# A flamingo layer on one core: order of the first projection chunk, and storing of the last output chunk

### What does this kernel compute?

```python
def proj(x, w, b):                       # 16 heads of 32
    y = x @ w.T + b
qh = proj(layernorm(x), w_q, b_q); kh = proj(ctx, w_k, b_k); vh = proj(ctx, w_v, b_v)
attn = softmax(qh @ kh.T / sqrt(32)); o = (attn @ vh) @ w_o.T + b_o
x = x + tanh(g_xattn) * o
h = fix(layernorm(x) @ w1 + b1)          # fix: round to multiples of 2^-8
h = fix(piecewise_linear_gelu(h))        # 32 cells of 0.25 on [-4, 4]
x = x + tanh(g_ffn) * fix(h @ w2 + b2)   # widths 512 -> 2048 -> 512
```

### Which lines change?

In the first chunk the key bias has a semaphore and a place in the load queue of its own, behind the value weights; the query weights come ahead of the other biases, and the gates behind the inputs of the second chunk. TensorE runs 18 transposes of the identity first. Four key tiles instead of two grow together; six banks are in turn instead of three (three are those that attention uses later); the last value tile is split in two parts (A and B) with transposes between; and the waits for weights and turned x go slice by slice. VectorE's order follows. At the end of the kernel, each of the four output tiles has its own signal (`ended`), its own pass through take, round and residual, and its own store.

```diff
@@ -259,7 +259,8 @@
 PCH = NT
 PNCH = TOK // PCH
 PTILES = 12
-FIRST_VALUES = (("V", 0), ("V", 1), ("T", 0), ("T", 1), ("V", 2), ("T", 2), ("T", 3), ("V", 3))
+FIRST_HALF = (("V", 0), ("V", 1), ("V", 2), ("T", 0), ("T", 1), ("A", 3), ("T", 2), ("T", 3), ("B", 3))
+WARM_UP = 18
 PBANKS = 3
@@ -315,7 +316,9 @@
         w_in = {w: m.sem(f"w_in{w}") for w in (2, 0)}
         wk_in = [m.sem(f"wk_in{k}") for k in range(KD)]
         c0_in = [m.sem(f"c0_in{k}") for k in range(KD)]
+        bk_in = m.sem("bk_in")
         b_in = m.sem("b_in")
+        gates_in = m.sem("gates_in")
         x_in = [m.sem(f"x_in{i}") for i in range(2)]
         c_in = [m.sem(f"c_in{i}") for i in range(2)]
         consts = m.sem("consts")
@@ -335,6 +338,12 @@
         pj_free = lead.pj_free
         k_stored, v_stored, q_stored = lead.k_stored, lead.v_stored, lead.q_stored
 
+        def bank(c, n):
+
+            if isinstance(c, int) and c == 0:
+                return (pj + lead.sm_ps)[n % (BANKS + RING)]
+            return pj[n % BANKS]
+
         x_v = x.rearrange("(c t p) d -> c p t d", p=P, t=TT)
         c_v = ctxT.rearrange("(k p) (c n) -> c p k n", p=P, n=CH)
         feat = lambda d: d.rearrange("(m p) (c n) -> c p m n", p=P, n=CH)
@@ -351,14 +360,14 @@
                 sp.dma_start(w_raw[1][:, k], weights(wkT)[:, k]).then_inc(wk_in[k], DMA)
                 sp.dma_start(ct[:, 0, k], c_v[0][:, k]).then_inc(c0_in[k], DMA)
             sp.dma_start(w_raw[2], weights(wvT)).then_inc(w_in[2], DMA)
+            sp.dma_start(bqk[:, 1], bk).then_inc(bk_in, DMA)
             sp.dma_start(xt[:, 0], x_v[0]).then_inc(x_in[0], DMA)
+            sp.dma_start(w_raw[0], weights(wqT)).then_inc(w_in[0], DMA)
+            sp.dma_start(bv_all[:], bv.partition_broadcast(P)).then_inc(b_in, DMA)
             sp.dma_start(bqk[:, 0], bq).then_inc(b_in, DMA)
-            sp.dma_start(bqk[:, 1], bk).then_inc(b_in, DMA)
-            sp.dma_start(bv_all[:], bv.partition_broadcast(P)).then_inc(b_in, DMA)
-            sp.dma_start(lead.gates[:, 0:1], g_x.partition_broadcast(P)).then_inc(b_in, DMA)
-            sp.dma_start(lead.gates[:, 1:2], g_f.partition_broadcast(P)).then_inc(b_in, DMA)
-            sp.dma_start(w_raw[0], weights(wqT)).then_inc(w_in[0], DMA)
             load(1, 1)
+            sp.dma_start(lead.gates[:, 0:1], g_x.partition_broadcast(P)).then_inc(gates_in, DMA)
+            sp.dma_start(lead.gates[:, 1:2], g_f.partition_broadcast(P)).then_inc(gates_in, DMA)
             sp.sem_inc(c_in[0], DMA)
             sp.sem_inc(k_stored, 2 * DMA)
             sp.sem_inc(v_stored, DMA)
@@ -447,11 +456,13 @@
 
             def high(c, n, dst, bias):
                 act.wait_ge(pj_done, TILES * c + n + 1)
-                nc.scalar.activation(dst, pj[n % BANKS][:], ACT.Identity, bias=bias).then_inc(hi_done, 1)
+                nc.scalar.activation(dst, bank(c, n)[:], ACT.Identity, bias=bias).then_inc(hi_done, 1)
 
             def chunk(i, par, more, first=False):
                 c = 2 * i + par
                 act.wait_ge(k_stored, 2 * DMA * c + 2 * DMA)
+                if first:
+                    act.wait_ge(bk_in, DMA)
                 for n in range(KD):
                     high(c, n, kh[:, n], bqk[:, 1, n:n + 1])
                 if first:
@@ -462,6 +473,8 @@
                     act.wait_ge(pj_done, TILES * c + 8)
                     c_high(i + par, 1 - par)
                 act.wait_ge(q_stored, 2 * DMA * c + 2 * DMA)
+                if first:
+                    act.wait_ge(b_in, 2 * DMA)
                 for n in range(KD):
                     high(c, 8 + n, qh[:, n], bqk[:, 0, n:n + 1])
@@ -472,9 +485,9 @@
                 act.wait_ge(c0_in[k], DMA)
                 nc.scalar.activation(c_hi[:, k], ct[:, 0, k], ACT.Copy).then_inc(c_hi_done, 1)
             w_high(2)
-            act.wait_ge(b_in, 5 * DMA)
             chunk(0, 0, True, first=True)
             chunk(0, 1, True)
+            act.wait_ge(gates_in, 2 * DMA)
             nc.scalar.activation(lead.gates[:], lead.gates[:], ACT.Tanh).then_inc(lead.gate_done, 1)
             with act.Fori(1, NCH // 2 - 1) as i:
                 for par in range(2):
@@ -523,7 +536,7 @@
 
             def low(c, n, nth, dst, hi, bias):
                 dve.wait_ge(hi_done, 8 * c + nth + 1)
-                nc.vector.scalar_tensor_tensor(out=dst, in0=pj[n % BANKS][:], scalar=bias, in1=hi.bitcast(F32),
+                nc.vector.scalar_tensor_tensor(out=dst, in0=bank(c, n)[:], scalar=bias, in1=hi.bitcast(F32),
                                                op0=ALU.add, op1=ALU.subtract).then_inc(pj_free, 1)
 
             def maxima(c, n):
@@ -535,24 +548,28 @@
 
             def add_bv(c, t):
                 dve.wait_ge(pj_done, TILES * c + 4 + t + 1)
-                nc.vector.tensor_tensor(vt[:, t], pj[(4 + t) % BANKS][:], bv_all[:], ALU.add).then_inc(pj_free, 1)
+                nc.vector.tensor_tensor(vt[:, t], bank(c, 4 + t)[:], bv_all[:], ALU.add).then_inc(pj_free, 1)
 
             def first_half():
 
-                for n in range(2):
-                    low(0, n, n, kl[:, n], kh[:, n], bqk[:, 1, n:n + 1])
+                key = lambda n: low(0, n, n, kl[:, n], kh[:, n], bqk[:, 1, n:n + 1])
+                dve.wait_ge(bk_in, DMA)
+                key(0)
                 moments(0, 0)
-                for n in range(2, KD):
-                    low(0, n, n, kl[:, n], kh[:, n], bqk[:, 1, n:n + 1])
+                key(1)
                 normalise(0, 0)
-                w_low(2, 0)
-                for kind, t in FIRST_VALUES:
-                    if kind == "V":
-                        if t == 0:
-                            dve.wait_ge(v_stored, DMA)
-                        add_bv(0, t)
-                    else:
-                        x_low(0, t)
+                key(2)
+                w_low(2, 0, (0, 1))
+                x_low(0, 0)
+                x_low(0, 1)
+                w_low(2, 0, (2, 3))
+                x_low(0, 2)
+                x_low(0, 3)
+                key(3)
+                dve.wait_ge(b_in, 2 * DMA)
+                dve.wait_ge(v_stored, DMA)
+                for t in range(TT):
+                    add_bv(0, t)
 
             def chunk(i, par, more, first=False):
                 c = 2 * i + par
@@ -580,7 +597,6 @@
                 w_low(0, 1, (k,))
                 c_low(0, 0, (k,))
             w_low(1, 2)
-            dve.wait_ge(b_in, 5 * DMA)
             chunk(0, 0, True, first=True)
             chunk(0, 1, True)
             with dve.Fori(1, NCH // 2 - 2) as i:
@@ -596,7 +612,7 @@
             def tile(c, n, products):
                 pe.wait_ge(pj_free, TILES * c + n + 1)
                 for j, (lhsT, rhs) in enumerate(products):
-                    mm = nc.tensor.matmul(pj[n % BANKS][:], lhsT, rhs, start=(j == 0), stop=(j == len(products) - 1))
+                    mm = nc.tensor.matmul(bank(c, n)[:], lhsT, rhs, start=(j == 0), stop=(j == len(products) - 1))
                 mm.then_inc(pj_done, 1)
                 if isinstance(c, int):
                     for i in max_tiles(c, n):
@@ -617,10 +633,13 @@
                 for mt in mts:
                     feature_tile(c, mt, 1, mt, c_hi, c_lo)
 
+            def value_products(t):
+                rows = slice(t * P, (t + 1) * P)
+                return [pr for k in range(KD) for pr in
+                        split3(c_hi[:, k, rows], c_lo[:, k, rows], w_hi[:, 2, k], w_lo[:, 2, k])]
+
             def value_tile(c, t):
-                rows = slice(t * P, (t + 1) * P)
-                tile(c, 4 + t, [pr for k in range(KD) for pr in
-                                split3(c_hi[:, k, rows], c_lo[:, k, rows], w_hi[:, 2, k], w_lo[:, 2, k])])
+                tile(c, 4 + t, value_products(t))
 
             def queries(c):
                 pe.wait_ge(w_lo_done, 3 * KD)
@@ -630,28 +649,51 @@
 
             def first_chunk():
 
-                pe.wait_ge(pj_free, 2)
+                def part(n, products, start, stop):
+                    for j, (lhsT, rhs) in enumerate(products):
+                        mm = nc.tensor.matmul(bank(0, n)[:], lhsT, rhs, start=start and j == 0,
+                                              stop=stop and j == len(products) - 1)
+                    if stop:
+                        mm.then_inc(pj_done, 1)
+
+                def freed(n):
+                    if n >= BANKS + RING:
+                        pe.wait_ge(pj_free, n + 1 - RING)
+
+                for _ in range(WARM_UP):
+                    nc.tensor.transpose(tp[0][:, 0:P], ident[:], ident[:])
                 for k in range(KD):
                     pe.wait_ge(w_lo_done, k + 1)
                     pe.wait_ge(c_lo_done, k + 1)
-                    for mt in range(2):
+                    for mt in range(KD):
                         cols = slice(mt * P, (mt + 1) * P)
-                        products = split3(w_hi[:, 1, k, cols], w_lo[:, 1, k, cols], c_hi[:, k], c_lo[:, k])
```

(66 more changed lines are left out.)

### Where does the old version spend its time?

How to read it: one execution, slowest core, us unless ns; L and a number is a source line. 1 busy time by engine, 2 the same in 40 slices (tenths; PEclk the granted TensorE clock), 3 DMA queues, 4 the chain that set the end, 5 groups by cost and what they waited for, 6 DMA issues and landing times.

```text
span 1888.1 us, 26597 instructions
## 1 busy us (share of the span) xinstructions
PE 1852.3 (98%) x9314; PEld 1234.6 (65%) x9314; DVE 1449.1 (77%) x2510; ACT 1071.4 (57%) x1895; POOL 1080.4 (57%) x429
## 2 busy tenths in 40 slices
PE   7999999999999999999999999999999999999997
PEld 6888886555555555555555444777888888888886
DVE  6456666888888888888888756677797887888986
ACT  4223224666666666666666675656565655655654
POOL 1000004899998999999998885773333333333332
PEclk9999999999999999999999999999999999999999
DMA  7567637743223444443223223992011010110110
GB/s 273 200 244 209 247 134 189 144 85 79 65 66 68 91 91 91 90 85 79 65 65 70 102 85 101 330 329 89 23 45 63 27 45 27 63 45 23 45 46 24
DMA packets 120693, 200.08 MB, mean 106 GB/s; under 512 B 11126, under 2 KB 43894, under 8 KB 120054
## 3 DMA queue, kind: packets, MB, share of 16 engines
q1 hardware_dynamic: 120572, 198.58, 36.5%
HBM read 122.43 MB, written 75.50 MB: 105 GB/s over the span
## 4 chain that ended last, share of the span: by engine, by line
PE 90%; DMA 3%; POOL 2%; ACT 2%; DVE 1%; issue 1%; SPq 1%; DVEq 0%; POOLq 0%; ACTq 0%
PE att_sm L230 14%; PE att_st L908 13%; PE prj_pj L599 13%; PE att_o L922 12%; PE att_st L1766 10%; PE att_sm L1766 9%; PE att_den L935 4%; PE att_den L1786 3%; PE att_st L1786 3%; PE att_sm L1786 3%; PE att_o L1786 3%; ACT att_probs L832 1%; DMA mrg_xt<-in_x 1%; PE prj_tp L613 1%; POOL mrg_xt L1158 1%
## 5 line engine op out<-in xcount | busy, mean ns | idle before, releaser
L237 DVE TENSOR_REDUCE att_mx<-att_sm 128x1 f32<-128x512 f32 x1024 | 626.5, 682 | 144.4 <-PE att_sm L230 144.4
L832 ACT ACTIVATE att_probs<-att_st 128x512 f32<-128x512 f32 x1024 | 522.7, 606 | 264.7 <-PE att_st L908 261.1
L796 POOL TENSOR_TENSOR att_psum<-att_probs 128x2048 f32<-128x2048 f32 x94 | 430.4, 4579 | 118.3 <-ACT att_probs L832 118.3
L1623 POOL TENSOR_TENSOR ffn_a<-ffn_a,ffn_v 128x512 f32<-128x512 f32 x128 | 219.7, 1716 | 370.3 <-DVE ffn_v L1636 370.3
L230 PE MATMUL att_sm<-att_ks,att_qs 96*128 96x512 f32 x1024 | 430.3, 422 | 1.1 <-DVE att_mx L237 1.0
L908 PE MATMUL att_st<-att_qs,att_ks 98*128 98x512 f32 x1024 | 391.2, 404 | 4.4 <-ACT att_probs L832 3.8
L230 PEld LDWEIGHTS att_sm<-att_ks,att_qs 96*128 96x128 f32 x1024 | 192.6, 188 | 182.6 <-issue 88.9
L792 POOL TENSOR_TENSOR att_psum<-att_psum,att_probs 128x2048 f32<-128x2048 f32 x62 | 285.0, 4597 | 9.3 <-POOL att_psum L792 0.5
L922 PE MATMUL att_o<-att_probs,att_vg 128*32 128x512 f32 x2048 | 247.0, 600 | 0.0
L908 PEld LDWEIGHTS att_st<-att_qs,att_ks 98*128 98x128 f32 x1024 | 190.7, 189 | 77.9 <-ACT att_probs L832 36.2
L1572 ACT ACTIVATE ffn_g<-ffn_v,mrg_lower_bias 128x512 f32<-128x512 f32 x128 | 92.8, 725 | 226.0 <-DVE ffn_v L1636 223.0
(11 more groups left out here) (173 smaller groups left out, 3234.3 us busy)
## 6 DMA issues: line engine op xcount, KB each, us to landing
att_qs<-q_hi SPq DMA_DIRECT2D x64, 256.0 KB, 10.0
att_ks<-k_hi SPq DMA_DIRECT2D x32, 512.0 KB, 10.5
prj_xt<-in_x SPq DMA_DIRECT2D x8, 1024.0 KB, 11.6
k_hi<-prj_kh SPq DMA_DIRECT2D x8, 1024.0 KB, 5.0
k_lo<-prj_kl SPq DMA_DIRECT2D x8, 1024.0 KB, 7.6
v<-prj_vt SPq DMA_DIRECT2D x8, 1024.0 KB, 4.3
att_qs<-q_lo SPq DMA_DIRECT2D x32, 256.0 KB, 8.6
att_ks<-k_lo SPq DMA_DIRECT2D x16, 512.0 KB, 14.5
```

Of the source, the lines that this page charges most:

```text
L237: nc.vector.tensor_reduce(self.mx2[h % 2][:, i // SB, i % SB:i % SB + 1], self.sm_ps[i % RING][:], AX_X, ALU.max).then_inc(self.sm_read, 1)
L796: nc.gpsimd.tensor_tensor(total[:], probs[:, e % PS], probs[:, e % PS + 1], ALU.add).then_inc(sum_done, 1)
L832: nc.scalar.activation(probs[:, s % PS, j], st_ps[(GH * s + j) % SCORES % RING][:], ACT.Exp, scale=SCALE).then_inc(exp_done, 1)
L1623: nc.gpsimd.tensor_tensor(a[:, b], a[:, b], v[:, b], ALU.subtract).then_inc(f_done, 1)
```

### How fast was the old version?

| | us |
|---|---|
| median of 3 runs | 1889.65 (1888.71 to 1889.94) |
| the profiled execution's own time | 1889.92 |
| its span | 1888.1 |
| TensorE busy | 1852.3 (98%) |
| VectorE busy | 1449.1 (77%) |
| TensorE busy in 0 to 10, 10 to 20, 20 to 30, 30 to 40 | 3.88, 6.61, 8.38, 10.00 |
| TensorE clock granted in these four stretches | 1.00, 1.00, 0.66, 1.00 |
| TensorE busy in 1860 to 1880, 1880 to 1889 | 16.63, 0.00 |
| bytes landed in the first 60 us | 15.01 MB |

### What happened to the run time?

New time over old: 0.993, so faster.

The changed kernel takes 1876.58 us (median of 4 runs, 1876.41 to 1877.13) against 1889.8 us for the kernel before: a ratio of 0.993, 95% interval 0.9912 to 0.9947. It is 13.2 us faster; the profiled executions differ by 13.3 us in their spans, 1874.8 against 1888.1.

A forecast was written before the change was run, and what follows sets the result against it. TensorE was taken to bound the kernel, so its idle or slow spells at both ends counted: 9.2 us at the start and 3.4 at the end, 1889.65 - 12.6 = 1877.0 us, expected between 1874.0 and 1881.5.

The forecast's parts named there:

- The start, forecast at 9.2 us: First chunk, up to the queries: removing TensorE's pause and half clock gains 10.4 us, less 0.5 for VectorE and 0.7 for warm-up.
- a ceiling of 10.4 us: First chunk: without a hole and at full clock queries start at 29.6, not 40.01; 5.0 us for the pause, rest half clock.
- The 0.5 us for VectorE: Change to the second chunk: VectorE is close behind TensorE there, so 0.5 us is taken off the start's gain.
- The 0.7 us for the clock: Kernel start: a warm-up that raises TensorE's clock late takes 0.7 us off the start's gain.
- The end, forecast at 3.4 us: Last chunk's output: VectorE's 6.5 us of work start 1.4 us sooner, and the smaller last store takes 2.0 us less.
- Both terms: Kernel end: VectorE starts 1.4 us sooner; the last store, a quarter of the bytes, takes 2.9 us and not 4.9.
- The feared other side: First chunk: VectorE's new order starves TensorE; new pauses with half clocks cost 16 us more, 1893 us; chance of slower 0.02.

### Why was the prediction right, and which terms were mis-sized?

The main cause of the gain of 13.2 us is that TensorE no longer stands still in the first chunk. Before, it paused for 5.01 us behind the biases and then ran its products at half speed; with the changed start (key bias loaded early, four key tiles and six banks instead of two and three, 18 transposes ahead) the second chunk's first product comes at 41.12 us instead of 50.89, which is 9.8 us. The end, finished and stored in four pieces, gives 3.3 us more. Between them the two profiled executions hardly differ: from the second chunk to the merge stage it took 1111.55 us in both, the merge stage 120.95 and 120.68, and the feed-forward stage 592.84 and 592.86.

**The start, forecast at 9.2 us, gave 9.8.** The prediction took a ceiling of 10.4 us, from 96 products at 0.227 us and 16 transposes at 0.109, and took 0.5 us off for VectorE and 0.7 for a late clock. The ceiling stands: the queries came at 30.23 against the 29.6 of the count. The 0.5 us for VectorE was mis-sized, it measured nothing: TensorE waited for VectorE not once in the first 90 us, though VectorE was 9.11 and 9.97 us busy in 20 to 30 and 30 to 40. The 0.7 us for the clock was 0.2 too small: four products still ran slowly, 1.84 us instead of 0.91. And the first product happened to start 0.45 us earlier than before; without that luck the gain would have been 9.3 us.

**The key bias came early, as forecast, but ScalarE did not start on it.** The prediction had it there by about 15 us; it landed at 13.8. ScalarE's first key tile started at 17.31 all the same, since it also needs SyncE's signal that the key buffer is free, and SyncE gives it only after the issue of its last load, at 17.15. TensorE had other work until then and lost nothing.

**What the start owes to which part, the prediction didn't separate; runs did.** It named the early key bias, the four tiles and the six banks side by side. They overlap almost wholly. Four tiles, six banks and VectorE's new order were only run together, so their shares stay open. The second chunk's first product starts at:

| start of the first chunk | us |
|---|---|
| as before (two executions) | 50.89, 48.52 |
| new load order alone | 44.77 |
| four key tiles, six banks and VectorE's order alone | 43.55 |
| these two together | 43.28 |
| four key tiles, six banks, VectorE's order and the transposes of the identity, old load order | 42.89 |
| the whole changed start (two executions) | 41.12, 41.39 |

Either of the two big parts alone takes 3.8 to 7.3 us off, by which of the two executions before it is held against, and together, without the transposes, they give 0.3 us more than the tiles alone. The reason shows in the trace of the kernel that kept the old load order but got the tiles: ScalarE still waits for the gates until 19.85, but TensorE has 48 key products and two value tiles with free banks to work on, up to 25.2 us. With the new load order alone TensorE still pauses for 1.9 us, since two tiles and three banks run out of work before ScalarE starts at 16.67, again behind SyncE's last issue. The transposes are worth 1.7 us in the trace with the new load order (from the first product to the thirteenth 3.71 us instead of 5.26); the medians of the whole times differ by only 0.7. With the old one they gain 0.7 at that mark, as TensorE then only arrives earlier at a wait of 1.5 us for normalised x.

**The clock was read rightly.** The prediction read half speed from the first products behind both pauses, 0.77 and 0.80 us where they take 0.39 later. The distance of the products behind them bears it out, 0.43 us against 0.227. The granted clock says the same of the second spell: in the kernel before it is 0.53 from 21 to 28 us, behind the pause, near its lower level of 1.2 GHz, and it is 1.00 there in the changed kernel. The Trainium skill says in "TensorE: Matmul & The Clock Gate", Part 1, that the array falls to 1.2 GHz when idle; these traces agree for pauses of 5.0 and 4.2 us, and behind one of 1.9 us the products kept their full speed.

**The end, forecast at 3.4 us, gave 3.3.** Both terms were of the right size: VectorE starts 1.4 us earlier relative to TensorE's last product and takes 6.5 us as before, and the last store takes 3.1 us where 2.9 were estimated. With a single store of 1 MB put back, the stretch behind TensorE's last product took 10.5 us instead of 8.6, and the store itself 4.96 us. With only the end changed, on the kernel before, that stretch took 8.7 us instead of 11.9, and the whole kernel 1886.7 us against 1889.1. The Trainium skill, "DMA: Bandwidth & Descriptors", Anatomy of one DMA, gives a transfer a fixed part and one that grows with its bytes; an estimate by its fit, which is for another path of issue, is 2.6 and 4.4 us for the two stores. The measured ones are longer by 0.5 and 0.6, and their difference, 1.9 us, agrees with its 1.8.

**Nothing was given back.** The feared other side, that VectorE's new order starves TensorE, did not come about.

**What stays open.** The old load order with the new tiles and the transposes made the whole kernel 4.85 us slower than the changed one, though its start is only 1.8 us later; the rest lies in the merge stage, which took 124.1 us there and 123.4 in the other kernel with the old order and the new tiles, against 120.7 in both executions of the full start. But with the new load order and without the transposes it took 122.4 with the tiles and 121.9 without them, and 121.0 in the kernel before. A long merge stage also does not always make a long kernel: with the old order, the tiles and no transposes the stretch before it took 1109.6 us instead of 1111.5, and this kernel was only 1.3 us slower than the same one with the new order (1878.52 against 1877.25). In the merge stage TensorE waits for the normalised x of VectorE several times (10.0 us in all in the kernel that was 4.85 us slower, against 6.8 in the changed one). Whether the start's order reaches so far or executions differ by so much was not settled.

### What carries over to other kernels?

When TensorE waits for a small input, look both ways: bring the input forward, and count what TensorE could do in the meantime if it had banks. Here the first alone left 1.9 us of a pause of 5.0, and the second alone left none; it helps whenever the input lands, as long as the work lasts. Then look at what else the waiting engine needs: here a signal that stood behind the issue of all loads. A last chunk is best finished and stored in pieces: the gain is the lead of the first piece and what the last store saves in bytes.

### What did the runs show of the hardware?

- A pause costs more than its length, and not always the same: behind 5.0 us of standing still, 14 products took 6.05 us (21.62 to 27.67) instead of 3.2, and in another execution of the same start only 7 were slow behind 4.2 us (3.15 us instead of 1.6). With the gates landing 1.1 us earlier there, the same code differed by 2.4 us.
- The granted clock does not show every slow spell. In the kernel before, it reads 1.00 for 5 to 10 us, while products come 0.43 us apart and not 0.23. The windows of the kernel before (stretch, its us, busy of TensorE, its weight loads, VectorE, ScalarE, GpSimd, granted clock, share of the DMA engines, GB/s):

```profile
5.00:10.00 5.00, 3.88 (x9) 3.13 (x10) 3.84 (x6) 3.41 (x6) 0.35 (x1) 1.00 1.00 349
21.00:28.00 7.00, 6.38 (x16) 5.09 (x17) 4.81 (x13) 1.71 (x4) 1.22 (x2) 0.53 0.69 260
```

- 18 transposes of the identity from 1.77 us on raised the clock only by 7.5 us in one execution; in another with the same transposes, only the first product (0.77 us from 6.06) was slow, and in a third none was (the first took 0.47 us from 6.26). Without them 12 or 13 products were slow in both executions of the four-tile start.
- A transfer of 0.5 KB can land late: in the kernel before the last gate, which stands behind four loads of 1024 KB and one of 256 KB in the queue, landed 11.7 us after its issue. Ahead of that, from 15.6 to 17.0 us, the DMA engines moved 22 GB/s in the mean, although three loads of 1024 KB behind it in the queue had not landed; the changed order shows no such hole from 11 to 22 us, at 387 GB/s in the mean. Why the hole is there was not tried.
